# Weighted values moved ahead of turns and projections in each attention step

### What is the reference?

```python
h = tok(log_dt, inv_A_real, A_imag, B_ri, x, 256)               # 8 images x 256 tokens x 256
h = concatenate([cls_tok, h], axis=1)                           # 257 tokens
h = h + attn(_layernorm(h))         # causal, 16 heads of 16; rotary turn and RMS norm of q and k
h = h + ffn(_layernorm(h))
# ffn: 16-head attention without a mask, then
hn2 = _layernorm(x, ln2_g, ln2_b)
idx = argmax(hn2 @ gate_w + gate_b)                             # one of 8 experts
moe = (relu(hn2 @ w1[idx] + b1[idx])) @ w2[idx] + b2[idx]       # 256 -> 1024 -> 256
return x + moe
# attention in either layer
att = softmax(q @ k.T / sqrt(16));  y = (att @ v) reshaped;  y @ W_proj
```

### What does the change do?

In each step TensorE issues the weighted values directly behind the scores, ahead of the late jobs (output projection, out0 turn, key turn, query projection, turn of the normalised output, turn of the maxima, class query scores). ScalarE copies their bank to OT directly behind the exponential, ahead of the evacuations of the late jobs. The functions called, and what they wait for, stay as they are.

```diff
@@ pe_attention
                 for n in who(s, "gate"):
                     pe_gate(pe, n)
                 pe_scores(pe, s)
+                for n, g in pv_group(s):
+                    pe_values(pe, n, g)
                 for n in who(s, "proj"):
                     pe_project(pe, n)
                 for n in who(s, "out0"):
@@
                     pe_turn_maxima(pe, n)
                 for n in who(s, "cq"):
                     pe_class_query_scores(pe, n)
-                for n, g in pv_group(s):
-                    pe_values(pe, n, g)
@@ act_attention
                 act_exp(act, s)
+                for n, g in pv_group(s):
+                    act_out(act, n, g)
                 if s == step_of(JOBS - 1, "gateT") + 1:
@@
                 for n in who(s, "mx"):
                     act_maxima(act, n)
-                for n, g in pv_group(s):
-                    act_out(act, n, g)
```

### What does the profiler show before the change?

How to read it: one execution, slowest core, us unless ns; L and a number is a source line. 1 busy time by engine, 2 the same in 40 slices (tenths; PEclk the granted TensorE clock), 3 DMA queues, 4 the chain that set the end, 5 groups by cost and what they waited for, 6 DMA issues and landing times.

```text
span 949.3 us, 19094 instructions
## 1 busy us (share of the span) xinstructions
PE 735.5 (77%) x7092; PEld 538.4 (57%) x7093; DVE 489.9 (52%) x1532; ACT 330.9 (35%) x525; POOL 365.3 (38%) x492
## 2 busy tenths in 40 slices
PE   0047558879779878888988998998873399999996
PEld 0046235456456556665655665665443388888885
DVE  8994465465565575563465454445124343334342
ACT  0001224455355354434534444433320233333330
POOL 6684254254354254461342543513113112222221
PEclk9999787789899799999999999999795599999999
DMA  3116700000000000000000000000008911111110
GB/s 110 56 28 154 250 2 1 1 2 1 2 1 2 1 2 2 2 1 1 2 1 24 24 2 23 24 2 24 23 23 277 370 48 52 51 50 45 39 49 0
DMA packets 31780, 41.99 MB, mean 44 GB/s; under 512 B 14003, under 2 KB 22732, under 8 KB 31440
## 3 DMA queue, kind: packets, MB, share of 16 engines
q1 hardware_dynamic: 26544, 29.29, 9.3%
q0 software_dynamic: 3072, 8.42, 3.0%
q10 hardware_dynamic: 2080, 3.15, 1.1%
HBM read 31.90 MB, written 9.99 MB: 44 GB/s over the span
## 4 chain that ended last, share of the span: by engine, by line
PE 61%; DVE 21%; DMA 7%; issue 6%; POOL 2%; ACT 2%; DVEq 0%; POOLq 0%; ACTq 0%
PE psT L804 10%; PE psB L835 7%; PE psT L992 6%; PE psB L1006 5%; DMA rows<-x_rows,idx 4%; PE psB L808 4%; PE psB L829 4%; PE psB L717 3%; PE psB L886 3%; DMA out<-rows 3%; PE psT L695 2%; DVE SJ L1390 2%; DVE NM L1394 2%; PE psB L705 2%; PE psT L815 2%
## 5 line engine op out<-in xcount | busy, mean ns | idle before, releaser
L804 PE MATMUL psT<-QF,KM 32*128 32x257 f32 (+2 forms) x1024 | 154.5, 392 | 22.5 <-ACT PT L1156 9.3
L1394 DVE TENSOR_REDUCE NM<-psB 128x2 f32<-128x512 f32 x128 | 82.5, 687 | 113.6 <-PE psB L808 113.4
L808 PE MATMUL psB<-KM,QF 32*128 32x256 f32 (+1 forms) x984 | 138.7, 401 | 1.5 <-DVE NM L1390 1.5
L804 PEld LDWEIGHTS psT<-QF,KM 32*128 32x128 f32 x1024 | 81.8, 194 | 62.2 <-issue 37.0
L1390 DVE CUSTOM_DVE_ANT_0 SJ<-psB,tableb 128x129 bf16<-128x129 f32 x236 | 70.5, 356 | 87.0 <-PE psB L808 86.4
L1158 ACT ACTIVATE PT<-psT 128x1028 f32<-128x1028 f32 x64 | 65.9, 1029 | 85.1 <-PE psT L815 78.7
L992 PE MATMUL psT<-xT,rows 128*128 128x128 f32 x768 | 92.9, 281 | 0.0
L992 PEld LDWEIGHTS psT<-xT,rows 128*128 128x128 f32 x768 | 89.9, 196 | 1.0
L1610 DVE TENSOR_SCALAR rows<-psT,b1t 128x128 f32<-128x128 f32 x192 | 54.1, 345 | 66.6 <-PE psT L992 66.6
L1006 PE MATMUL psB<-w,rows 128*128 x384 | 86.7, 380 | 0.0
L808 PEld LDWEIGHTS psB<-KM,QF 32*128 32x128 f32 x984 | 81.9, 191 | 4.1 <-DVE NM L1390 2.3
(11 more groups left out here) (334 smaller groups left out, 1437.7 us busy)
## 6 DMA issues: line engine op xcount, KB each, us to landing
w<-in_w SPq DMA_DIRECT2D x8, 1024.0 KB, 11.8
w1a<-in_w SPq DMA_DIRECT2D x8, 512.0 KB, 7.2
w1b<-in_w SPq DMA_DIRECT2D x8, 512.0 KB, 13.6
x_rows<-rows SPq DMA_DIRECT2D x7, 513.0 KB, 3.9
x_lane<-xs_sb ACTq DMA_DIRECT2D x32, 64.0 KB, 2.0
rows<-x_lane SPq DMA_DIRECT2D x32, 64.0 KB, 2.4
wqkv<-in_wqkv SPq DMA_DIRECT2D x2, 768.0 KB, 4.7
x_rows<-rows ACTq DMA_DIRECT2D x2, 513.0 KB, 9.3
```

The costliest lines, as they stand in the source:

```text
L804: pe.matmul(score_t_ps(n, h, i), key_of(n, h, slice(1 + i * P, 1 + (i + 1) * P)), query_of(n, h, slice(q0, T)), start=True, stop=False, sk ...
L808: mm = pe.matmul(score_ps(s, m, h, i), query_of(m, h, slice(1 + i * P, 1 + (i + 1) * P)), key_of(m, h, slice(0, 1 + (i + 1) * P) if layer_ ...
L1394: e = dve.tensor_reduce(NM[n % 2][:, :, c:c + 1], score_bank(s, h).rearrange("p (j q) -> p j q", j=2), AX, ALU.max)
```

### What were the times without the change?

| | |
|---|---|
| median of 3 runs | 954.11 us (952.45 to 960.22) |
| profiled execution | 951.22 us, its span 949.3 us |
| TensorE matmul busy | 735.5 us (77%) |
| VectorE, GpSimd, ScalarE busy | 489.9, 365.3, 330.9 us |
| mean granted TensorE clock | 0.921 |
| 200 to 300 us (first layer): TensorE busy, clock | 81.55 us, 0.90 |
| 300 to 400 us (first layer): TensorE busy, clock | 84.04 us, 0.91 |
| 500 to 600 us (second layer): TensorE busy, clock | 90.49 us, 1.00 |

### What happened to the run time?

Slower: a run takes 0.79% more time than it did.

The kernel with the new order took 960.52 us (median of 20 runs, 955.7 to 973.26), the kernel before 953.33 us (median of 20 runs, 949.81 to 963.93). The ratio is 1.0079, with a 95% interval of 1.0056 to 1.0102: about 7 us slower. Medians here are of all runs; ratios leave out the runs counted as slow, more than 1.5% above the fastest of their kernel: two of the 20 with the new order, and three of the 13 runs of the kernel before beside the experiments. The profiled execution took 959.61 us, its span is 957.9 us.

What follows compares the result with a forecast made beforehand. TensorE was taken to set the pace in the 128 interior steps, so its waits decide. The terms -13 - 7 + 13.5 + 12 gave about +5.5 us, hence 958 us, range 945 to 970.

Steps and rivals of the forecast that it cites:

- the values fill the key turn's wait for yb: First layer: values fill the key turn's wait for VectorE's yb, 1.9 us for each of 7 pairs, -13 us.
- turn of the maxima, both layers: Step 7: OT copy, then maxima copy, leave TensorE idle 0.9 us, 15 times, +13.5; second layer's filled waits give -7.
- v projection waits for the query projection's evacuation: Second layer, one shared bank: v projection waits for the 0.84 us evacuation, 1.25 us with handover, about 6 times.
- gate waits for the addition: Second layer, one shared bank: gate waits for the 0.69 us addition, 0.8 us with handover, about 6 times.
- this possibility: First layer: denser work may keep the granted clock (0.90) higher and give back a few microseconds.
- short waits: Second layer: some short waits for the row maxima vanish behind the filled wait of the maxima turn, -2 us.
- OT copy (0.39 us): Step 7: ScalarE's OT copy (0.39) now precedes the maxima copy (0.38), within TensorE's idle time of about 0.9 us.
- The way to about 940 us: First layer's filled waits hold full clock and existing waits absorb the 0.9 us gaps; faster by over 1%: chance 0.14.
- 84 to 90% busy in the attention stretches: 128 interior steps: TensorE sets the pace at 84 to 90% busy, with ScalarE and VectorE at half load.

### Why was the prediction right in the sum, and where its terms missed?

The time was forecast as 958 us, within 945 to 970. It fell inside, 2.5 us above the point, and the balance of a gain in the first layer and a larger loss in the second is what the runs show. The main cause of the slower time is that in the second layer the late job of a step, issued behind the weighted values, has its single PSUM bank emptied with nothing on TensorE to cover it. With the new order in the second layer alone the kernel took 974.52 us, 20.1 us over the 954.43 us of the kernel before beside it. With the new order in the first layer alone it took 938.68 us, 15.8 us under it. With the old order put back only in the steps of the second layer's query and output projections, that layer lost 4.3 us in place of 19.4. Where the query projection and the v projection behind it had different banks, the new order cost nothing (0.00 us, twice); with one bank it cost 1.20 us.

That the total came so near is in part luck. Against the terms as predicted, those below miss by +3.2, -6.9, -0.6, +2.8, -1.7 and +3.1 us, and these errors cancel to -0.1 us.

The terms can be read from how the starts of the exponentials shift from step to step between the two traces. Most steps without a change repeat to 0.01 or 0.02 us; those that don't lie in or beside stretches of the low clock. At step 0, ahead of any change, the traces already stand 1.84 us apart, and 5.66 us are added up to step 127:

| term | predicted | measured |
|---|---|---|
| first layer: the values fill the key turn's wait for yb, with what the clock did around it | -13 | -9.8 |
| turn of the maxima, both layers: exposed copy, less the waits filled | +13.5 - 7 = +6.5 | -0.4 |
| v projection waits for the query projection's evacuation, 6 times | +7.5 | +6.9 |
| gate waits for the addition, 6 times | +4.8 | +7.6 |
| exponential of step 67 starts earlier | none | -1.7 |
| low clock and the rest | none | +3.1 |

- The key turn. That the weighted values would fill the wait of TensorE for VectorE's yb was right. Its size was taken from seven waits of 16.5 us, but two of them come before the first values, and a third stays in part: the five that values can fill went from 12.1 to 5.1 us. The exponentials behind these five come 12.0 us earlier in all (2.3 us in step 12, for one), the waits filled and faster matmuls together. Some 6.6 us come back in the steps behind them: TensorE now meets VectorE's row maxima (behind the key turn at 309.8 us it waits 0.58 us for them, where it did not wait before), and single stretches run at the low clock, such as an output projection of 3.09 us where the same one took 1.99 before. And 4.3 us of the -9.8 are no filled wait for yb: in steps 4 to 6, where the key turn did not wait in either trace, a stretch had a granted clock of 0.71 before and 1.00 after. Over the first layer the clock rose from 0.90 to 0.94, and of the 13.8 us gained there 7.4 us are busy time of the same matmuls. The prediction named this possibility but left it out of its sum. The higher clock is no accident of one run: the four profiled kernels with the new order in the first layer had 0.94 to 0.96 there, the two with the old one 0.89 and 0.90. That it is the filled waits which raise it no run shows by itself.
- The turn of the maxima was the mis-sized step. The prediction charged 0.9 us at 15 turns and gave back 5 us, with 2 more for short waits. Six of the 15 turns cost 0.75 to 0.82 us, near the 0.9 predicted, and one, in a stretch of the low clock, cost 1.43. The other eight cost 0.26 us at most or gained. In five of them the turn had stood waiting for VectorE, 1.00, 1.88, 2.23, 0.53 and 1.16 us (the last three for the copy of the class scores), which the values now fill in whole or in part: 3.35 us gained at step 64 and 2.48 at step 56. In two (0.00 and 0.26 us) TensorE had a projection of the class tokens, 1.0 us into another bank, to run while ScalarE copied. In all the turns came out even in place of +6.5.
- The order of ScalarE mattered less than the prediction made it. It put the OT copy (0.39 us) ahead of the copy of the maxima into the exposed time. With TensorE's new order and ScalarE's old one the exposed time shrank by 0.08 us only, since the OT copy starts while TensorE still turns the maxima. What is exposed is the turn itself, the handover and the copy of the maxima.
- The v projection: 1.25 us were predicted, and 1.20 us measured, in five of the six. The gate was taken as 0.8 us and cost 1.05 us in four of six, and 1.76 and 1.62 us in the other two, where stretches run at the low clock (0.84 before and 0.70 after, between 660 and 715 us). The 0.78 us wait was right. The other 0.27 us goes at least in part with overlap that the wait takes away: before, the values started 0.17 us ahead of the end of the output projection, and the gate 0.07 us ahead of the end of the values.
- The way to about 940 us that the prediction named had two parts. The clock of the first layer did rise, but the gaps of the second were not taken up by waits that exist already: TensorE's other waits there stayed (8 for the normalised output of 10.3 us before, 7 of 8.9 us after). With the steps of the query and the output projection put back in the second layer, and the rest of the change left in, the kernel took 945.59 us.
- A reading that changes nothing in the sum: TensorE was said to be 84 to 90% busy in the attention stretches, and from 200 to 300 us it was 82% busy (81.55 us).
- One thing was not seen: at the seam between the layers the exponential of step 67 waits for the weighted values of its own step, and gets them 1.7 us earlier.

TensorE's clock showed its two levels in the durations: 16 matmuls of the values took 1.51 us in one stretch and 0.86 us in another. The Trainium skill, in "TensorE: Matmul & The Clock Gate", Part 1, names two states of the clock, 1.2 and 2.4 GHz, and says the low one follows idleness. By that rule filled waits give speed back as well, and the trace agrees for the first layer (0.90 to 0.94, with TensorE's time without work down from 44.5 to 38.1 us).

### What carries over to other kernels?

When two pieces of work trade places in an in-order queue, ask for each what it covered: the later one waits less for its inputs, but the one now in front no longer hides the evacuation of the other, and that wait shows only at the next user of the same bank. Where the two jobs had different banks, the exposed evacuation cost nothing (0.00 us for 0.84); with one bank it cost more than its own duration (1.20 us for 0.84, 1.05 for 0.69). To see what a gain is made of, compare the busy time of the same matmuls between two marks: in the first layer more than half of it was clock. A change that is good in one stage and bad in the next is best tried stage by stage: the sum of 0.8% hid -1.6% and +2.2%.

### What did the hardware show beside?

VectorE's chain for the maxima (L1417 to L1430) is five tiny operations on 128x32 elements (four in the first layer), and how long they take goes with what GpSimd does beside them. The timeline of the kernel before has them at 421 us beside GpSimd's operations:

```profile
421.72 0.53 DVE L1424 TENSOR_SCALAR MS<-NM 128x32 bf16<-128x32 f32 x1
422.28 0.56 DVE L1426 SCALAR_TENSOR_TENSOR NR<-NM,MS 128x32 f32<-128x32 f32 x1
422.88 1.02 DVE L1428 CAST MS<-NR 128x32 bf16<-128x32 f32 x1
```

```profile
421.60 0.61 POOL L1703 TENSOR_TENSOR KcB<-pvec,KFc 128x256 f32<-128x256 f32 x1
422.17 0.63 POOL L1682 TENSOR_SCALAR_AFFINE_SELECT PT<-PT 128x512 f32<-128x512 f32 x1
422.77 1.08 POOL L1778 TENSOR_TENSOR rows<-rows,lnv 128x512 f32<-128x512 f32 x1
423.82 0.63 POOL L1682 TENSOR_SCALAR_AFFINE_SELECT PT<-PT 128x512 f32<-128x512 f32 x1
```

and at 663 us, with GpSimd idle:

```profile
663.38 0.18 DVE L1424 TENSOR_SCALAR MS<-NM 128x32 bf16<-128x32 f32 x1
663.60 0.19 DVE L1426 SCALAR_TENSOR_TENSOR NR<-NM,MS 128x32 f32<-128x32 f32 x1
663.82 0.18 DVE L1428 CAST MS<-NR 128x32 bf16<-128x32 f32 x1
```

Each of the slow ones ends within 0.1 us of the end of a GpSimd operation, so 0.18 us of work becomes up to 1.02 us. It is so in the whole trace of the kernel before: from step 0 on, 23 of these operations took 0.35 us or more, and every one of them ran beside a GpSimd operation and ended within 0.1 us of its end; all that had none beside them took 0.18 or 0.19 us. At step 63 it held up the copy of the class scores, which VectorE does behind the chain, and TensorE waited 2.2 us for it, the wait which the new order filled. The Trainium skill, in "SBUF — State Buffer", section "SBUF: two separate sides", says that VectorE and GpSimd share one pair of ports, and that where a VectorE operation needs it (in a two-port mode, or with two inputs in SBUF while GpSimd reads there), whoever starts first keeps it for the whole instruction; the trace agrees, though no run here put GpSimd's work elsewhere to prove it.
